# Four moves in the order of work of a convolution stage: a transpose of PE, two chains of DVE, a wait of POOL and eight weight splits

## The chip, the cores and the metric

The kernel runs on one core of a Trainium2 chip. The metric is the device time of one execution in microseconds (us); the time before is 1909.35 us, the median of three runs.

## What is computed

The reference is two blocks on 16 images of 128 channels and 32 x 32 pixels. Each block has a convolution part and a mixture-of-experts feed-forward part, and layer norms between them. Only the first convolution part is touched by the change:

```python
x = x + L0_conv(ln_channels(x))
# L0_conv: pooled = mean(x); h = silu(pooled @ w1.T + b1); probs = softmax(h @ w2.T + b2)
#   two of four experts per image, each a 3x3 convolution, group norm, silu;
#   shared: a 1x1 convolution, group norm, silu
#   out = shared + sum of gate * expert
t = t + L0_ffn(ln_tokens(t))     # 16384 tokens, router over 8 experts, top 2
x = x + L1_conv(ln_channels(x))
t = t + L1_ffn(ln_tokens(t))
```

The weights of the last feed-forward part (`L1_ffn_w1`, `L1_ffn_w2`) are split into a high and a low half-precision part while the first convolution runs.

## The kernel before

The program is written by engine: each engine has its own list of instructions, in an order set by hand, and semaphores join them. An engine executes its list in order; a wait holds whatever stands behind it. PE is TensorE, DVE VectorE, ACT ScalarE, POOL GpSimd and SP the queue that starts plain loads.

The first convolution stage ("A_") is a loop over images. Each engine has an `a_step(i)`, in which it works on image i and on its neighbours: `nxt` = i + 1, `old` = i - 1, `older` = i - 2. On DVE the loop is written out (`straight`); on the others it is a hardware loop with the first and last steps written out (`sweep`).

In step i PE does the following (L842 ff.). Expert 1 of image i, first half of the pixels (`conv_half(i, 1, 0, ...)`, nine taps of three matmuls each), broken up by the transpose of the next image x (`xcm`, into the PSUM pair `tp`) after two taps, and by `group_mean(old, 2)` after four: a product with a group matrix that gives the means and variances of the group norm of the older image's second expert. Then `positions(older)`. Then the second half (`conv_half(i, 1, 1, ...)`), broken up by the transpose of `acc[old]`, the finished sum of the older image, again into `tp`; this one is called the turn. It waits for the semaphores A_acc2 (the sum is complete) and A_ntm (ACT has read x out of `tp`). Then the router's logits of `old` (`a_logits`), the transpose of `ntm` (the normalised next image, "cm"), expert 2 in two halves with small products between its taps (the product that waits for `hb` and for A_gn_read1 among them, L904), and the shared 1x1 convolution of `nxt`.

DVE (L1822 ff.) has chains of small instructions, each waiting for the one before it. `weave` interleaves chains: one instruction of the first, one of the second, and again. `group_stats(old, 2)` takes bn_stats of a convolution from PSUM and ends with L1716, for which PE's `group_mean` waits. `group_affine(old, 2)` starts with L1728, which waits for that group mean (A_gn_done2), and ends with L1745, which gives scale and bias to ACT. `token_stats` takes the statistics of the next image, eight bn_stats (L1535), eight bn_aggr, a reciprocal root. `accumulate` adds gate times expert into `acc`. `route_stats` waits for A_tok_copied, that is until ACT has copied the turned `acc` out. `direct_low` (L1459) computes the low part of one of eight chunks of 128 x 1024 weights from the high part, which ACT's `direct_high` (L1109) has written: chunks 0 to 3 at the end of ACT's step 1, chunks 4 to 7 at the end of its step 2.

ACT (L1146 ff.) has silu2 of `old` (L1144), then `normalise` of `nxt` (L1114, eight activations, writes `ntm` out of `tp`, A_ntm), then the copy of the turned `acc` (L1159), the padded copy of the normalised image (L1166), silu1, silu0 of `nxt`, and the rows of `old` (L1114 again, from `tokens`).

POOL (L672 ff.) has 16 indirect scatters of the older image's rows (L645) and then acc0: `acc[nxt] = act_o + xcm[nxt]` (L682).

Of the kernel before, what the change touches and what calls it, by code (L numbers as in the profile page):

```python
# [47 lines left out]
TAPS = 9  # L48
# [122 lines left out]
def build(nc, a, out):  # L171
# [6 lines left out]
    with ctx:  # L178
# [5 lines left out]
        def apart(eng):  # L184


            eng.sem_inc(sem("passed_waits"), 1)
# [400 lines left out]
        def _(pool_e):  # L588
# [83 lines left out]
            def a_step(i):  # L672
                scatters("A_", i + (-2), 2)
                nxt = i + 1
                if live(nxt, IMAGES):

                    pool_e.wait_ge(sem("A_silu0"), nxt.b + 1)
                    if some(nxt.b - 1):
                        pool_e.wait_ge(sem("A_logits_done"), nxt.b - 1)
                    apart(pool_e)  # L680
                    pool_e.wait_ge(sem("A_xt_done"), upto(nxt.b + 2, IMAGES))
                    pool_e.tensor_tensor(acc[nxt.u], act_o[of(0)], xcm[nxt.u], ALU.add).then_inc(sem("A_acc0"), 1)  # L682

            def rows_then_tiles(step, p, n, dst, limit, per):
# [43 lines left out]
        def _(pe):  # L728
# [113 lines left out]
            def a_step(i):  # L842
                older, old, nxt = i + (-2), i + (-1), i + 1
                regs = []
                if live(i, IMAGES):
                    pe.wait_ge(sem("A_gate_ready"), i.b + 1)
                    apart(pe)
                    regs += [pe.value_load(eidx[0:1, i.u, k:k + 1], min_val=0, max_val=EC - 1) for k in range(2)]
                    if some(i.b):
                        pe.wait_ge(sem("A_silu1"), i.b)  # L850
                    conv_half(i, 1, 0, regs, range(2))
                if live(nxt, IMAGES):
                    pe.wait_ge(sem(f"x_loaded{nxt.u}"), nxt.h * 16 + 16)
                    if some(nxt.b):
                        pe.wait_ge(sem("A_silu0"), nxt.b)
                    turn(tp, [xcm[nxt.u][:, tt * P:(tt + 1) * P] for tt in range(TPI)]).then_inc(sem("A_xt_done"), 1)
                if live(i, IMAGES):
                    conv_half(i, 1, 0, regs, range(2, 4))
                if live(old, IMAGES):
                    group_mean(old, 2)  # L860
                if live(i, IMAGES):
                    conv_half(i, 1, 0, regs, range(4, TAPS))
                if live(older, IMAGES):
                    positions("A_", older)
                if live(i, IMAGES):
                    conv_half(i, 1, 1, regs, range(7))
                if live(old, IMAGES):
                    pe.wait_ge(sem("A_acc2"), old.b + 1)
                    pe.wait_ge(sem("A_ntm"), upto(old.b + 3, IMAGES))
                    if not live(nxt, IMAGES):  # L870
                        pe.wait_ge(sem("A_silu0"), IMAGES)
                    turn(tp, [acc[old.u][:, tt * P:(tt + 1) * P] for tt in range(TPI)]).then_inc(sem("A_tok_done"), 1)
                if live(i, IMAGES):
                    conv_half(i, 1, 1, regs, range(7, TAPS)).then_inc(sem("A_conv_done1"), 1)
                if live(old, IMAGES):
                    a_logits(old)
                if isinstance(i.b, int) and i.b == 0:
                    maxima(2)
                if live(nxt, IMAGES):
                    pe.wait_ge(sem("A_ntm"), nxt.b + 1)  # L880
                    if some(nxt.b - 1):
                        pe.wait_ge(sem("A_tok_copied"), nxt.b - 1)
                    turn(tp, [ntm[:, tt, :] for tt in range(TPI)]).then_inc(sem("A_cm_done"), 1)
                if live(i, IMAGES):
                    if some(i.b):
                        pe.wait_ge(sem("A_silu2"), i.b)
                    conv_half(i, 2, 0, regs, range(3))
                if live(nxt, IMAGES):
                    pe.wait_ge(sem("A_padh_done"), nxt.b + 1)
                    if some(nxt.b - 1):  # L890
                        pe.wait_ge(sem("A_gn_read2"), nxt.b - 1)
                    pe.matmul(sm_a[0:8, 8:9], vec("rw1", 0, 8), pool[:, nxt.u, :], start=True, stop=True).then_inc(sem("A_r1_done"), 1)
                if live(i, IMAGES):
                    conv_half(i, 2, 0, regs, range(3, 5))
                    group_mean(i, 1)
                if isinstance(i.b, int) and i.b == 0:
                    spread_scales(2)
                if live(i, IMAGES):
                    conv_half(i, 2, 0, regs, range(5, 7))
                if live(nxt, IMAGES):  # L900
                    pe.wait_ge(sem("A_hb"), nxt.b + 1)
                    if some(nxt.b):
                        pe.wait_ge(sem("A_gn_read1"), nxt.b)
                    pe.matmul(sm_a[:, 16:16 + EC], hb[0:8, nxt.u, :], w2r[0:8, :], start=True, stop=True).then_inc(sem("A_r2_done"), 1)  # L904
                    pe.wait_ge(sem("A_padl_done"), nxt.b + 1)
                    conv_half(nxt, 0, 0, regs)
                    conv_half(nxt, 0, 1, regs).then_inc(sem("A_conv_done0"), 1)
                if live(i, IMAGES):
                    conv_half(i, 2, 0, regs, range(7, TAPS))
                    conv_half(i, 2, 1, regs, range(4))  # L910
                if live(nxt, IMAGES):
                    group_mean(nxt, 0)
                if live(i, IMAGES):
                    conv_half(i, 2, 1, regs, range(4, TAPS)).then_inc(sem("A_conv_done2"), 1)
# [403 lines left out]
        def _(dve):  # L1318
# [503 lines left out]
            def a_step(i):  # L1822
                older, old, nxt = i + (-2), i + (-1), i + 1
                has_older, has_old, has, has_nxt = (live(x, IMAGES) for x in (older, old, i, nxt))
                weave(has_old and group_stats(old, 2))
                if has_nxt:
                    dve.wait_ge(sem("A_xt_done"), nxt.b + 1)
                    if some(nxt.b):
                        apart(dve)
                        dve.wait_ge(sem("A_ntm"), nxt.b)  # L1830
                    apart(dve)
                weave(has_nxt and token_stats(lambda tt: tp_tok[:, tt, :], 1e-6, image_stats, sem("A_image_stats")),
                      has_old and group_affine(old, 2))
                if isinstance(i.b, int) and i.b == -1:
                    weave(late_maxima(range(5)))
                if isinstance(i.b, int) and i.b == 0:
                    weave(late_maxima(range(5, 8)))
                    late_largest()
                weave(has_old and accumulate(old, 2, 5),
                      has_older and route_place(older))  # L1840
                if isinstance(i.b, int) and 2 <= i.b <= 8:
                    weave(direct_low(range(0 if i.b == 2 else i.b - 1, i.b)))
                if isinstance(i.b, int) and i.b == IMAGES:
                    early_table(TOKENS)
                weave(has_old and route_stats("A_", old),
                      has and later(4, group_stats(i, 1)))
                if has_nxt:
                    dve.wait_ge(sem("A_padh_done"), nxt.b + 1)
                    inside = [x[nxt.u][:, 1:H + 1, 1:W + 1] for x in (pad_h, pad_l)]
                    dve.tensor_tensor(inside[1], tp.rearrange("p (h w) -> p h w", h=H), inside[0], ALU.subtract).then_inc(sem("A_padl_done"), 1)  # L1850
                    dve.wait_ge(sem("A_h8"), nxt.b + 1)
                    dve.tensor_scalar(hb[0:8, nxt.u, :], ones_f[0:8, :], h8[0:8, nxt.u, :], None, ALU.mult).then_inc(sem("A_hb"), 1)
                if isinstance(i.b, int) and i.b == 0:
                    power_steps(2)
                weave(has and group_affine(i, 1),
                      has_old and route_choose(old, 0))
                if isinstance(i.b, int) and i.b == 0:
                    late_scales()
                weave(has_nxt and group_stats(nxt, 0))
                weave(has_nxt and a_gates(nxt),  # L1860
                      has and accumulate(i, 1, 2),
                      has_nxt and later(4, group_affine(nxt, 0)))

            straight(dve, IMAGES, a_step)

# [345 lines left out]
```

## Time and profile before

| | |
|---|---|
| median of three runs | 1909.35 us |
| the profiled execution | 1909.35 us |
| its span, first to last instruction | 1907.6 us |
| mean granted TensorE clock | 0.949 |
| PE busy | 1651.6 us, 87% of the span |
| DVE busy | 1451.6 us, 76% |
| ACT busy | 1014.7 us, 53% |
| POOL busy | 1052.7 us, 55% |

The span is cut by stages: the first convolution runs up to about 600 us, and what follows it is not touched. Busy shares are means over stages. In the rows below, an idle time in brackets stands before the instruction, with the instruction that released it. A matmul's end is modelled: consecutive matmuls overlap, so the distance of their starts tells their pace.

### The profile page before, as it was taken

To read this page: it belongs to the slowest core of one execution; us is meant where nothing else is said; L and a number is where in the kernel's file an instruction comes from. 1 tells how busy PE (TensorE), PEld (TensorE's weight loads), DVE (VectorE), ACT (ScalarE), POOL (GpSimd) and SP (SyncE) were. 2 spreads that over 40 slices of the span, in tenths; PEclk is the share of its full clock that TensorE was granted. 3 is DMA by queue.
4 is the path that set the end of the run, shared out by engine and by line. 5 is a ranking of instruction groups with operands and counts; after the bars stand their busy time and mean duration, and the time that the engine had idled before them with its cause. 6 is when DMAs were issued, how large, how long until landed. Compare 5 with 4: busy or idle time off the path is not lost.

```text
span 1907.6 us, 39107 instructions
## 1 busy us (share of the span) xinstructions
PE 1651.6 (87%) x9187; PEld 930.3 (49%) x9188; DVE 1451.6 (76%) x5238; ACT 1014.7 (53%) x1725; POOL 1052.7 (55%) x1198
## 2 busy tenths in 40 slices
PE   1699999999996699999999963899989679999957
PEld 1454545454543255555555532455555444444457
DVE  5778888888887477777777756877777568888856
ACT  1436454545443477777777742465566345555524
POOL 2004565656564677777777764266665346666610
PEclk8799999999997799999999985999999979999989
DMA  9601111111112322222222204122310042222156
GB/s 271 200 12 46 45 53 48 47 53 48 52 40 67 105 79 78 79 78 80 84 80 78 67 26 123 46 75 71 90 53 26 20 115 80 79 79 70 30 143 210
DMA packets 180066, 149.09 MB, mean 78 GB/s; under 512 B 19302, under 2 KB 161822, under 8 KB 179960
## 3 DMA queue, kind: packets, MB, share of 16 engines
q1 hardware_dynamic: 153336, 98.05, 18.4%
q0 software_dynamic: 26624, 49.93, 7.8%
q14 instruction: 77, 0.63, 0.1%
q8 instruction: 29, 0.48, 0.1%
HBM read 76.00 MB, written 77.34 MB: 80 GB/s over the span
## 4 chain that ended last, share of the span: by engine, by line
PE 56%; DVE 21%; ACT 8%; issue 8%; DMA 3%; POOL 2%; ACTq 1%; SPq 1%; DVEq 0%; POOLq 0%
PE banks L782 13%; PE banks L784 13%; PE banks L783 12%; PE banks L777 9%; PE banks L997 5%; ACT work L1114 3%; ACT work L1210 2%; PE banks L1007 2%; DVE small L1535 1%; DVE small L1510 1%; DVE small L1506 1%; POOL slot_rows L645 1%; ACTq L1209 1%; DVE small L1705 1%; DVE small L1706 1%
## 5 line engine op out<-in xcount | busy, mean ns | idle before, releaser
L666 POOL DMA_INDIRECT ffn_rows<-work x448 | 486.4, 1086 | 237.3 <-issue 167.8
L645 POOL DMA_INDIRECT slot_rows<-work,small x384 | 386.2, 1006 | 280.4 <-issue 141.1
L777 PE MATMUL banks<-small,work 128*128 128x128 f32 x1216 | 176.3, 282 | 122.3 <-ACT work L1114 89.0
L1922 DVE TENSOR_TENSOR work<-work 128x512 f16<-128x512 f32 x376 | 261.4, 695 | 12.5
L782 PE MATMUL banks<-work,wb_h 128*128 128x512 f16 x648 | 247.4, 382 | 17.7 <-DVE work L1959 13.1
L784 PE MATMUL banks<-work,wb_l 128*128 128x512 f16 x648 | 247.6, 382 | 0.0
L783 PE MATMUL banks<-work,wb_h 128*128 128x512 f16 x648 | 247.5, 382 | 0.0
L1938 DVE SCALAR_TENSOR_TENSOR work<-banks,small,work 128x512 f32<-128x512 f32 x216 | 161.6, 748 | 102.7 <-ACT work L1224 102.3
L777 PEld LDWEIGHTS banks<-small,work 128*128 128x128 f32 x1216 | 142.0, 145 | 185.7 <-issue 104.2
L782 PE MATMUL banks<-work,wa_h 128*128 128x512 f16 x576 | 221.4, 384 | 6.4 <-issue 6.4
L783 PE MATMUL banks<-work,wa_h 128*128 128x512 f16 x576 | 221.1, 384 | 0.0
L784 PE MATMUL banks<-work,wa_l 128*128 128x512 f16 x576 | 221.0, 384 | 0.0
L1114 ACT ACTIVATE work<-tokens,small 128x128 f32 (+1 forms) x384 | 152.6, 481 | 107.7 <-DVE small L2051 103.1
L1224 ACT ACTIVATE work<-banks,small 128x512 f32<-128x512 f32 x216 | 148.4, 687 | 98.4 <-PE banks L784 98.2
L1246 ACT ACTIVATE work<-work 128x512 f16<-128x512 f32 x216 | 134.6, 623 | 47.1 <-DVE work L1938 47.1
L1144 ACT ACTIVATE work<-banks,small 128x1024 f32<-128x1024 f32 x48 | 57.7, 1203 | 156.0 <-DVE small L1745 156.0
L782 PE MATMUL banks<-work,wd_all 128*128 128x512 f16 x320 | 123.1, 385 | 6.4 <-issue 4.8
L783 PE MATMUL banks<-work,wd_all 128*128 128x512 f16 x320 | 122.9, 384 | 0.0
L784 PE MATMUL banks<-work,wd_all 128*128 128x512 f16 x320 | 122.8, 384 | 0.0
L682 POOL TENSOR_TENSOR work<-work 128x1024 f32<-128x1024 f32 x16 | 37.6, 2350 | 146.0 <-PE banks L777 146.0
L1230 ACT ACTIVATE work<-banks,small 128x512 f32<-128x512 f32 x160 | 102.0, 684 | 20.8 <-PE banks L784 12.1
L997 PE MATMUL banks<-work,wb_l 128*128 128x512 f16 x432 | 106.7, 388 | 4.8 <-DVE wb_l L2025 4.8
(337 smaller groups left out, 3128.1 us busy)
## 6 DMA issues: line engine op xcount, KB each, us to landing
wa_l<-slot_rows SPq DMA_DIRECT2D x112, 264.0 KB, 2.8
work<-ffn_rows SPq DMA_DIRECT2D x32, 512.0 KB, 5.3
work<-in_x SPq DMA_DIRECT2D x16, 512.0 KB, 3.3
ffn_rows<-small SPq DMA_DIRECT2D x32, 256.0 KB, 3.8
out_image<-work SPq DMA_DIRECT2D x16, 512.0 KB, 3.1
ffn_rows<-work POOLq DMA_INDIRECT x448, 2.2
slot_rows<-work,small POOLq DMA_INDIRECT x384, 2.3
slot_rows<-small SPq DMA_DIRECT2D x17, 264.0 KB, 3.2
```

What stands on the lines that cost most here:

```text
L645: pool_e.indirect_dma_start(slots, bass.IndirectOffsetOnAxis(ap=slot_i[:, row_buffer(p, i, k), tt:tt + 1], axis=0), rows[row_buffer(p, i, ...
L666: pool_e.indirect_dma_start(dst, bass.IndirectOffsetOnAxis(ap=idg[old.v][:, qq, 0:1].bitcast(I32), axis=0), yt[old.u][:, qq, :], None, bou ...
L777: last = pe.transpose(dst[:, tt * P:(tt + 1) * P], x, ident)
L782: pe.matmul(dst, wh, nh, start=start, stop=False)
L783: pe.matmul(dst, wh, nl, start=False, stop=False)
L784: return pe.matmul(dst, wl, nh, start=False, stop=stop)
L997: last = pe.matmul(pair[i.u][:, half * 512:(half + 1) * 512], diag[i.u][:, w, k, :], vpad[i.u][:, v, h0 + dy:h0 + dy + H // 2, dx:dx + W], ...
L1114: last = act.activation(dst(tt), src(tt), ACT.Identity, scale=s.rstd[:, tt:tt + 1], bias=s.bias[:, tt:tt + 1])
L1224: act.activation(sg[m], psum[:, 2 + 2 * m, :], ACT.Silu, scale=scale[:, S1:S1 + 1]).then_inc(sem(p + "silu"), 1)
L1246: act.activation(gh[i.u][:, j, :], g32[j], ACT.Copy).then_inc(sem(p + "gh_done"), 1)
L1922: dve.tensor_tensor(gl[i.u][:, j, :], g32[j], gh[i.u][:, j, :], ALU.subtract).then_inc(sem(p + "gl_done"), 1)
L1938: dve.scalar_tensor_tensor(out=g32[j], in0=psum[:, 3 + 2 * m, :], scalar=scale[:, NS + S1:NS + S1 + 1], in1=sg[m], op0=ALU.mult, op1=ALU.m ...
```

## The change

On POOL, acc0 of the next image no longer waits until PE has transposed the image after it (A_xt_done). On PE, the turn of `acc[old]` comes after five taps of the second half, not seven, and the logits follow it at once, ahead of the other taps. On DVE, the chain `group_affine(old, 2)` is named first in its `weave` and `token_stats` second. `direct_low` no longer has its chunks at images 2 to 8 (two in the first of these, then one each) in the middle of the step, but at the ends of steps 1, 2 and 3 (three, three and two chunks).

```diff
@@ gpsimd, a_step
                     pool_e.wait_ge(sem("A_silu0"), nxt.b + 1)
                     if some(nxt.b - 1):
                         pool_e.wait_ge(sem("A_logits_done"), nxt.b - 1)
-                    apart(pool_e)
-                    pool_e.wait_ge(sem("A_xt_done"), upto(nxt.b + 2, IMAGES))
                     pool_e.tensor_tensor(acc[nxt.u], act_o[of(0)], xcm[nxt.u], ALU.add).then_inc(sem("A_acc0"), 1)
@@ tensor, a_step
                 if live(i, IMAGES):
-                    conv_half(i, 1, 1, regs, range(7))
+                    conv_half(i, 1, 1, regs, range(5))
                 if live(old, IMAGES):
                     pe.wait_ge(sem("A_acc2"), old.b + 1)
                     pe.wait_ge(sem("A_ntm"), upto(old.b + 3, IMAGES))
                     if not live(nxt, IMAGES):
                         pe.wait_ge(sem("A_silu0"), IMAGES)
                     turn(tp, [acc[old.u][:, tt * P:(tt + 1) * P] for tt in range(TPI)]).then_inc(sem("A_tok_done"), 1)
+                    a_logits(old)
                 if live(i, IMAGES):
-                    conv_half(i, 1, 1, regs, range(7, TAPS)).then_inc(sem("A_conv_done1"), 1)
-                if live(old, IMAGES):
-                    a_logits(old)
+                    conv_half(i, 1, 1, regs, range(5, TAPS)).then_inc(sem("A_conv_done1"), 1)
@@ vector, a_step
-                weave(has_nxt and token_stats(lambda tt: tp_tok[:, tt, :], 1e-6, image_stats, sem("A_image_stats")),
-                      has_old and group_affine(old, 2))
+                weave(has_old and group_affine(old, 2),
+                      has_nxt and token_stats(lambda tt: tp_tok[:, tt, :], 1e-6, image_stats, sem("A_image_stats")))
...
-                if isinstance(i.b, int) and 2 <= i.b <= 8:
-                    weave(direct_low(range(0 if i.b == 2 else i.b - 1, i.b)))
...
                 weave(has_nxt and a_gates(nxt),
                       has and accumulate(i, 1, 2),
                       has_nxt and later(4, group_affine(nxt, 0)))
+                if isinstance(i.b, int) and i.b in (1, 2, 3):
+                    weave(direct_low(range(3 * i.b - 3, min(3 * i.b, 8))))
```

## Rows read from the trace of the kernel before

**Rows 1.** The page: span, busy us (share) and instructions of each engine

```profile
span 1907.6 us, 39107 instructions
PE 1651.6 (87%) x9187; PEld 930.3 (49%) x9188; DVE 1451.6 (76%) x5238; ACT 1014.7 (53%) x1725; POOL 1052.7 (55%) x1198
```

**Rows 2.** Windows of the stage: length, busy us (count), clock, DMA share, GB/s

```profile
core 0: us, PE busy (x) PEld busy (x) DVE busy (x) ACT busy (x) POOL busy (x), PEclk, DMA share, GB/s
127.60:548.15 420.55, 407.47 (x2250) 213.79 (x2250) 358.40 (x2064) 214.09 (x372) 226.73 (x205) 1.00 0.14 46
```

**Rows 3.** Timeline of PE: the turns of steps 1, 2, 4 and 14

```profile
127.60 1.07 PE L777 MATMUL banks<-small,work 128*128 128x128 f32 x8
...
161.06 1.09 PE L777 MATMUL banks<-small,work 128*128 128x128 f32 x8 [1.43 <-ACT work L1114]
...
226.96 1.04 PE L777 MATMUL banks<-small,work 128*128 128x128 f32 x8
...
548.15 1.04 PE L777 MATMUL banks<-small,work 128*128 128x128 f32 x8
```

**Rows 4.** Timeline of PE, step 11: start us, us, instruction

```profile
441.05 1.06 PE L777 MATMUL banks<-small,work 128*128 128x128 f32 x8 [0.24 <-ACT work L1144]
...
443.25 0.28 PE L826 MATMUL banks<-small 128*128 128x2 f32 x2
...
446.94 0.38 PE L782 MATMUL banks<-work,wa_h 128*128 128x512 f16 x1
...
451.55 1.04 PE L777 MATMUL banks<-small,work 128*128 128x128 f32 x8
...
461.88 0.35 PE L904 MATMUL banks<-small 8*128 8x4 f32 x2 [0.36 <-DVE small L1728]
```

**Rows 5.** Timeline of ACT, step 11: `ntm`, then silu0

```profile
448.44 2.89 ACT L1114 ACTIVATE work<-banks,small 128x128 f32<-128x128 f32 x8
...
471.80 1.20 ACT L1144 ACTIVATE work<-banks,small 128x1024 f32<-128x1024 f32 x1 [1.81 <-DVE small L1745]
```

**Rows 6.** Timeline of DVE, step 11 and the start of step 12

```profile
442.37 1.68 DVE L1535 BATCH_NORM_STATS2 small<-banks 128x6 f32<-128x128 f32 x8 [0.89 <-PE banks L777]
443.97 0.14 DVE L1728 COPY small<-banks 128x2 f32<-128x2 f32 x1
...
447.09 0.22 DVE L1745 SCALAR_TENSOR_TENSOR small<-small 128x1 f32<-128x1 f32 x1
...
471.68 0.69 DVE L1705 BATCH_NORM_STATS2 small<-banks 128x6 f32<-128x512 f32 x1
...
473.36 0.22 DVE L1716 SCALAR_TENSOR_TENSOR small<-small 128x1 f32<-128x1 f32 x1
```

**Rows 7.** Timelines of POOL, DVE and PE at the last acc0

```profile
569.92 2.37 POOL L682 TENSOR_TENSOR work<-work 128x1024 f32<-128x1024 f32 x1
...
569.97 2.35 DVE L1716 SCALAR_TENSOR_TENSOR small<-small 128x1 f32<-128x1 f32 x1
...
572.37 0.38 PE L826 MATMUL banks<-small 128*128 128x2 f32 x2 [1.52 <-DVE small L1716]
...
572.79 0.16 DVE L1728 COPY small<-banks 128x2 f32<-128x2 f32 x1 [0.48 <-PE banks L826]
```

**Rows 8.** Timeline of POOL: acc0 at the end of step 11

```profile
474.30 2.35 POOL L682 TENSOR_TENSOR work<-work 128x1024 f32<-128x1024 f32 x1 [1.00 <-PE banks L777]
```

**Rows 9.** Timelines of ACT, step 1, and DVE, step 2: silu0, direct_high, direct_low

```profile
147.61 1.20 ACT L1144 ACTIVATE work<-banks,small 128x1024 f32<-128x1024 f32 x1 [1.76 <-DVE small L1745]
...
152.89 4.25 ACT L1109 ACTIVATE wd_all<-tokens,small 128x1024 f16<-128x1024 f32 x4
...
160.97 2.47 DVE L1459 SCALAR_TENSOR_TENSOR wd_all<-tokens,small,wd_all 128x1024 f16<-128x1024 f32 x2
```

**Rows 10.** Windows, and the PE timeline, around a low granted clock

```profile
85.35 0.61 PE L782 MATMUL banks<-work,wa_h 128*128 128x512 f16 x1 [2.84 <-issue]
...
88.00:90.00 2.00, 2.00 (x14) 1.52 (x13) 0.49 (x3) 0.00 (x0) 0.66 (x1) 0.86 0.00 0
...
600.00:602.00 2.00, 0.00 (x0) 0.00 (x0) 1.72 (x11) 0.00 (x0) 0.97 (x1) 0.64 0.56 222
```

## The prediction

> **What bounds the kernel now.** I read the page first [rows 1]: TensorE (PE) is busy for 1651.6 us of 1907.6. That is a mean over stages, so I went to the stage that the diff touches, the first convolution, by the windows view [rows 2]. From 127.60 to 548.15 us, thirteen image steps, PE is busy 407 of 421 us at a granted clock of 1.00; DVE has 358, ScalarE (ACT) 214, GpSimd (POOL) 227. The reader is to see that this stage is PE's, with about 1 us of idle per step.
>
> Next the starts of the PE transposes of `acc` ("the turn", T below) [rows 3]: 226.96 to 548.15, ten steps, is 32.12 us each. In step 2 the turn began 1.43 us late, and its releaser is ACT L1114, the eight activations that write `ntm`; they also read the PSUM bank pair `tp`, which the turn overwrites.
>
> Then one steady step on three engines. PE [rows 4]: the transpose of x at 441.05, the group mean of the older image at 443.25, the second half of expert 1 from 446.94, the turn at 451.55, the router product that waits for `hb` at 461.88. Matmuls of 0.38 us start every 0.22, so the bracketed idle of 0.24 and 0.36 are gaps of about 0.41 and 0.52 us: 0.93 in all. ACT [rows 5]: after silu2, `ntm` runs from 448.44 for 2.89 us, to 451.33. The turn at 451.55 therefore has only 0.2 us to spare. DVE [rows 6]: statistics of x from 442.37, the first affine instruction L1728 at 443.97, the last (L1745, silu2's releaser) ends at 447.31. Three things hang in series: PE's group mean, DVE's affine chain, ACT's silu2 and `ntm`. PE covers them with convolution taps, and the cover is nearly exactly used up.
>
> **The PE edit.** The turn comes after 5 taps in place of 7. Seven taps take 4.61 us [rows 4], so it is asked for 1.32 us earlier. Nothing is added: the same 54 expert matmuls, 8 transposes, 8 logit products. Its wait is for A_acc2 and for `ntm`, and `ntm` has 0.2 us of slack, so this alone buys a stall of 1.1 us per step; behind it in PE's queue stand the logits, four taps, the cm transposes, everything.
>
> **The DVE order.** Before, DVE spends the time in which PE gets to the group mean on eight bn_stats (1.6 us) and L1728 follows. Now L1728 is first and DVE is in order: it stands idle until the group mean is out, and the bn_stats come after it, ahead of the second affine instruction. From group mean to L1728 takes 0.42 us in the last step [rows 7]; I take 0.35 when PE is not cold from a wait. Then bn_stats 1.7; then the rest of the chain, which was 447.31 - 443.97 = 3.34, less L1728 itself and one interleaved step, 3.0 (L1745 now leads its round); 1.13 from L1745's end, through silu2, to the first `ntm` (447.31 to 448.44); 2.89; 0.06 to the turn. Sum 9.13 us from the group mean to the turn. PE's own work between them is 3.69 (443.25 to 446.94) and 5/7 of 4.61, 3.29: 6.98. The stall is 2.15 us per step: 1.1 from the tap move, 1.0 from the order. Bounds: 1.1 if the order costs nothing, 2.6 if each hand-over is slow.
>
> **What the earlier turn gives back.** `A_tok_copied`, and so DVE's route_stats, run on the turn, not on PE's position. Two taps (1.32 us) move behind the turn, so relative to PE the DVE chain is 1.3 us ahead. That covers both gaps (0.52 waits on DVE; 0.41 on silu0, whose releaser is DVE too): minus 0.93 per step. conv_done1 becomes later by two taps and the logits, but group_stats was behind it by DVE's own work and only just meets it. From the turn to the next group mean PE had 443.25 + 32.12 - 451.55 = 23.82; less 0.93 plus 1.32 it is 24.2.
>
> **The POOL edit.** acc0 (2.35 us) no longer waits for the next x transpose. It starts when silu0 is done and the 16 scatters are out: silu0 starts at T + 20.25 (471.80 - 451.55 [rows 5]) and, with 1.20 us, ends at T + 21.45, the scatters end at 474.30 - 1.00 = 473.30 [rows 8], T + 21.75. So acc0 runs from about T + 22.0 to T + 24.35, 0.85 us earlier than now. The cost lies in what DVE does then. The last step shows it [rows 7]: there the wait was already met, acc0 ran at 569.92, and DVE's L1716, normally 0.22 us, took 2.35 and ended with acc0; PE waited 1.52 us. In the new kernel L1716 is due at T + 22.4 in every step, so it ends at T + 24.4 and PE's group mean starts at T + 24.45 in place of 24.2: 0.25 us. Bounds: 0, and 2.1 if nothing hid it. The cover is PE's x transpose and two taps, which follow silu0 by themselves. The Trainium skill (SBUF — State Buffer, Who interferes with whom) says that a DVE instruction with two SBUF inputs and a GpSimd one that reads SBUF exclude each other, the first holding the port to its end. By that rule, the trace agrees with 2.35 us in place of 0.22. By the rule alone, with no look at the cover, the sum would be 2.1 us per step. The x load is released earlier; it was not late.
>
> The new period is 24.45 + 9.13 = 33.6 us against 32.12: +1.5.
>
> **direct_low.** Before, one chunk a step for images 2 to 8 (two in the first) stood where DVE waits for `A_tok_copied`, hidden but for the first; a chunk is 1.28 us, two 2.47 [rows 9]. Removing them gains nothing on the path. Now three stand at the end of step 1, three of step 2, two of step 3, and each waits for its direct_hi, which ACT writes at the very end of the same step. silu0 at 147.61, direct_high from 152.89, 1.06 each [rows 9]: it starts 5.28 us after silu0. Step 1 waits for the third chunk: T + 20.25 + 5.28 + 3.19 + 1.28 = T + 30.0. Behind it in DVE's queue is group_stats of the older image, 1.90 us (471.68 to 473.58 [rows 6]); PE's group mean waits for that, until T + 32.0, and the turn comes 9.13 later, at T + 41.2. Step 2 needs ACT's second chunk: T + 20.25 + 5.28 + 2.12 + 1.28 + 1.95 + 9.13 = 40.0. Step 3 waits for nothing, but its two chunks meet acc0: DVE at T + 22.8, acc0 then, L1716 free at T + 25.2, the turn at T + 34.4. The three sum to 115.6 us; before, 226.96 - 127.60 = 99.36. Extra: 16.2.
>
> A PE idle of 7 us costs clock: it was 0.64 in the window from 600 us, in which PE did nothing, so the lower of its two levels (1.2 GHz, half) for most of it; and 0.86 in the window from 88 us, so back at 2.4 GHz from 88.6, after matmuls from 85.35 on [rows 10]. Some 3.2 us at half level lose 1.6 us, and the 2.15 us stall before the turn absorbs them. I book 0.
>
> **Sum.** First turn 0.9 (1.0 of the DVE order less slack); the three special steps 16.2; ten steady steps 14.8; the last image, where two taps more follow the turn, 0.3. Together 32.2 us. The profiled execution took 1909.35 us, 1.75 of it outside the span, which is also the median. So 1941.5.
>
> **Rivals.**
> 1. *The chunks cost little* (DVE finds direct_hi ready or catches up): only the +1.5 in 14 steps, 21 us: 1930. Against: the ACT rows put direct_high 5.28 us behind silu0. Chance 0.10.
> 2. *The steps are neutral*, `ntm` being ready as early as the turn asks because the affine chain starts sooner: only the waits on direct_hi, about 12 to 16: 1923. It decides if L1728 gains over 1 us; the rows give it 0.4 and then put 1.6 of bn_stats behind it. Chance 0.08.
> 3. *Faster*: the place is the turn. If nothing held it at 5 taps, PE would recover its 0.93 us in 14 steps, minus 13 us, and the first steps' chunks would have to fit within the late ACT: 1896 to 1905. It decides when `ntm` ends before T - 1.3. Chance 0.03. No change, from mixtures of this and rival 2: 0.03.
> 4. *The clock falls at every stall.* Loss of about 1.6 us, of which the path takes 1.4, in 14 steps: 1961. Against: the stall of 1.43 us in step 2 left the clock at 1.00 [rows 2, 3]. For: the new ones are 2.15. Chance 0.08.
> The forecast itself: 0.68, own range 1933 to 1950. The range, with rival 1 in and most of rivals 2 and 4 out, is 1926 to 1954. What a measurement here can tell is about 0.2%, 4 us: faster 0.03, same 0.03, slower 0.94.
>
> **What would show it.** Turns (PE L777) 33.6 us apart with 2 us of idle released by ACT L1114; steps 1 to 3 of 41, 40 and 34 us, with a PE idle of 7 to 8 us ahead of L826 in the first two and DVE idle on ACT L1109; L1716 at 2 us in most steps with little PE idle behind it; gaps at L904 and the x transpose gone; DVE idle ahead of L1728. I would be wrong if steps stay at 32.1 us, if the chunks' wait is shorter than ACT's order says, or if L1716's delay reaches PE in full.

## The result, and the profile after

The changed kernel takes 1972.82 us (median of four runs, 1970.19 to 1975.29) against 1909.09 us for the kernel before on the same chip. The ratio is 1.0339, 95% interval 1.0326 to 1.0352: 63.7 us slower, where 32 were forecast. The direction was right, the size was not: 1972.8 lies above the range, which ended at 1954.

The page of the changed kernel, against [rows 1]: a span 65.9 us longer, and 37.9 us more of PE "busy" for the same 9187 matmuls.

```profile
span 1973.5 us, 39089 instructions
PE 1689.5 (86%) x9187; PEld 947.3 (48%) x9188; DVE 1473.1 (75%) x5238; ACT 1015.7 (51%) x1725; POOL 1052.3 (53%) x1198
```

More busy time for the same work is the first hint of a slower clock. The windows view of the changed kernel, from turn to turn, answers to [rows 2, 3] (length, busy us of PE, its weight loads, DVE, ACT and POOL with counts, granted clock, DMA share, GB/s):

```profile
131.90:175.74 43.84, 35.49 (x173) 18.10 (x174) 30.77 (x163) 20.02 (x32) 2.35 (x1) 0.84 0.04 13
175.74:216.78 41.04, 33.77 (x174) 17.25 (x173) 30.71 (x161) 20.01 (x32) 19.18 (x17) 0.88 0.12 40
216.78:251.06 34.28, 31.27 (x175) 16.36 (x173) 29.51 (x160) 15.87 (x28) 19.56 (x17) 1.00 0.15 48
251.06:609.39 358.33, 337.76 (x1730) 174.11 (x1731) 286.07 (x1581) 158.58 (x280) 184.75 (x170) 0.93 0.13 44
```

So the 65.9 us of span lie here: the first turn comes 4.3 us later (131.90 for 127.60); the next three steps take 119.2 us for 99.4, 19.8 more; the ten steady steps 358.3 for 321.2, 37.1 more, at a clock of 0.93 for 1.00; after the last of these turns it is 4.7 more. Of the 4.3, 3.2 are there already at the PE transpose of x ahead of that turn (120.34 for 117.13), and in the thirteen kernels of the experiments, one profile each, that transpose falls anywhere between 117.20 and 120.80, so these 3.2 can't be put down to the change. The other 1.1 can: from that transpose to the turn it is 11.56 us for 10.47. Of the 4.7, 1.4 lie in the first 90 us behind the last turn, and 3.2 in later stages, whose length differs by 4.5 us among the other kernels.

Two steady steps on PE, the turns at 285.97 and 322.63, against [rows 4]:

```profile
285.97 1.09 PE L775 MATMUL banks<-small,work 128*128 128x128 f32 x8 [1.98 <-ACT work L1111]
286.90 2.67 PE L792 MATMUL banks<-small,work 128*128 128x8 f32 x16
...
289.42 0.59 PE L780 MATMUL banks<-work,wa_h 128*128 128x512 f16 x1
...
322.63 1.09 PE L775 MATMUL banks<-small,work 128*128 128x128 f32 x8 [2.06 <-ACT work L1111]
...
348.32 0.38 PE L824 MATMUL banks<-small 128*128 128x2 f32 x2
...
357.57 1.09 PE L775 MATMUL banks<-small,work 128*128 128x128 f32 x8 [1.97 <-ACT work L1111]
```

The stall of 2 us is there, released by `ntm`, in every steady step: forecast 2.15. But the logits (L792) take 2.67 us, and the tap matmuls behind them 0.59 to 0.63 each, not 0.38. The granted clock, microsecond by microsecond in that step (columns as above; the clock is the third number from the end):

```profile
286.00:287.00 1.00, 1.00 (x10) 1.00 (x10) 0.12 (x2) 0.00 (x0) 0.00 (x0) 1.00 0.00 0
287.00:288.00 1.00, 1.00 (x11) 1.00 (x9) 0.00 (x0) 0.73 (x1) 0.99 (x1) 0.86 0.00 0
288.00:289.00 1.00, 1.00 (x7) 1.00 (x6) 0.47 (x3) 0.29 (x1) 0.70 (x1) 0.50 0.20 68
...
294.00:295.00 1.00, 1.00 (x7) 0.73 (x6) 0.27 (x1) 0.00 (x0) 0.69 (x2) 0.72 0.09 30
295.00:296.00 1.00, 1.00 (x9) 0.68 (x7) 1.00 (x3) 0.40 (x1) 0.69 (x2) 1.00 0.12 38
```

It falls to its lower level (1.2 GHz) at 287.7 us, not in the idle but in the middle of the logit products, and is back at 294.6, 6.8 us later; in the step after, 3.4 us later. Steps alternate between 36.7 and 34.9 us. Before, no steady step had this.

POOL and DVE at the end of the step, the answer to [rows 7], now in a steady step:

```profile
345.88 2.36 POOL L680 TENSOR_TENSOR work<-work 128x1024 f32<-128x1024 f32 x1 [1.06 <-ACT work L1141]
...
346.51 1.75 DVE L1713 SCALAR_TENSOR_TENSOR small<-small 128x1 f32<-128x1 f32 x1
...
348.74 0.16 DVE L1725 COPY small<-banks 128x2 f32<-128x2 f32 x1 [0.47 <-PE banks L824]
```

L1713 (L1716 before) is an operation on one column, and it ends with acc0, as forecast; PE comes to the group mean (L824) without a wait. And the chunks at the end of step 1, DVE and PE:

```profile
160.21 3.67 DVE L1456 SCALAR_TENSOR_TENSOR wd_all<-tokens,small,wd_all 128x1024 f16<-128x1024 f32 x3 [6.47 <-ACT wd_all L1106]
...
165.88 0.58 PE L824 MATMUL banks<-small 128*128 128x2 f32 x2 [8.35 <-DVE small L1713]
```

### The profile page after: what moved, and what is told of

Read it like the earlier page. It is cut to its first block, busy times and chain, and to the rows that moved or that the text cites. A ratio compares the mean times of both kernels' runs of the same rounds, so it can differ in the third digit from the quotient of the medians.

```text
span 1973.5 us, 39089 instructions
## 1 busy us (share of the span) xinstructions
PE 1689.5 (86%) x9187; PEld 947.3 (48%) x9188; DVE 1473.1 (75%) x5238; ACT 1015.7 (51%) x1725; POOL 1052.3 (53%) x1198
## 4 chain that ended last, share of the span: by engine, by line
PE 64%; DVE 14%; ACT 8%; issue 6%; DMA 3%; POOL 2%; ACTq 1%; SPq 1%; DVEq 0%; POOLq 0%
PE banks L780 15%; PE banks L781 15%; PE banks L782 14%; PE banks L775 10%; PE banks L994 5%; ACT work L1111 5%; ACT work L1207 2%; PE banks L1004 2%; PE banks L792 1%; DVE small L1532 1%; POOL slot_rows L645 1%; DMA wb_h<-ffn_rows 1%; DVE small L1507 1%; ACTq L1206 1%; DVE small L1503 1%
## 5 line engine op out<-in xcount | busy, mean ns | idle before, releaser
L1919 DVE TENSOR_TENSOR work<-work 128x512 f16<-128x512 f32 x376 | 261.4, 695 | 12.6
L780 PE MATMUL banks<-work,wa_h 128*128 128x512 f16 x576 | 233.2, 405 | 2.8 <-issue 2.8
L781 PE MATMUL banks<-work,wa_h 128*128 128x512 f16 x576 | 232.7, 404 | 0.0
L782 PE MATMUL banks<-work,wa_l 128*128 128x512 f16 x576 | 231.6, 402 | 0.0
L680 POOL TENSOR_TENSOR work<-work 128x1024 f32<-128x1024 f32 x16 | 37.9, 2368 | 162.9 <-ACT work L1141 162.9
L1227 ACT ACTIVATE work<-banks,small 128x512 f32<-128x512 f32 x160 | 102.1, 685 | 20.2 <-PE banks L782 11.5
```

Source lines behind the costliest of these rows:

```text
L780: pe.matmul(dst, wh, nh, start=start, stop=False)
L781: pe.matmul(dst, wh, nl, start=False, stop=False)
L782: return pe.matmul(dst, wl, nh, start=False, stop=stop)
L1919: dve.tensor_tensor(gl[i.u][:, j, :], g32[j], gh[i.u][:, j, :], ALU.subtract).then_inc(sem(p + "gl_done"), 1)
```

## Experiments: one part undone

All ratios below are to the kernel before on the same chip; a price in us is the ratio less one, times 1910, by which the changed kernel's own is 65. The first four kernels are the changed one with one part put back.

**u1: the logits last again, the turn after five taps.**

```diff
                     turn(tp, [...]).then_inc(sem("A_tok_done"), 1)
-                    a_logits(old)
                 if live(i, IMAGES):
                     conv_half(i, 1, 1, regs, range(5, TAPS)).then_inc(sem("A_conv_done1"), 1)
+                if live(old, IMAGES):
+                    a_logits(old)
```

> The changed kernel with one thing undone: the logits stand behind the last four taps again, the turn stays after five. Theory 1 (the granted clock falls because the 2 us stall, the transposes and the 16 narrow logit matmuls follow each other with no taps between): the stall stays about 2.1 us, the clock is 1.00 in nearly all steady steps, a step takes 33.5 us in place of 35.8, and the kernel takes about 1945 us (1938 to 1952). Rival (the stall alone takes the clock down): steps stay at 35.8 us with stretches at 0.50, the kernel at 1965 to 1973.

Measured: 1952.2 us, ratio 1.0205 (1.0188 to 1.0222), 39 us slower than before: 26 of the 65 are gone. The stall is still 2 us. Its ten steady steps:

```profile
249.33:589.62 340.29, 318.26 (x1730) 167.61 (x1731) 285.70 (x1581) 158.58 (x280) 186.21 (x170) 0.98 0.14 46
```

Seven of the ten took 33.2 to 33.7 us at 1.00 (the prediction's 33.6), three 34.9 to 35.4 at 0.95. Theory 1 has most of it, though the time ends just above its range. In the other three the clock fell at the end of the 2 us stall or within 0.3 us of the turn's start, before taps or logits had a part in it. Here it falls at 384.0, the turn being at 383.78:

```profile
383.78:384.78 1.00, 1.00 (x6) 1.00 (x7) 0.08 (x1) 0.00 (x0) 0.04 (x1) 0.62 0.00 0
```

So the stall can do it without the logits, only less often: three steps of ten, where the changed kernel has ten of ten.

**u2: the whole PE edit undone** (`range(7)`, `range(7, TAPS)`, logits last; acc0, DVE order and chunks as changed).

> The changed kernel with the whole PE edit undone: turn after seven taps, logits last. Theory 1: the stall before the turn is 0.8 to 1.0 us, the clock stays at 1.00, a steady step takes 32.2 to 32.6 us, and what is left is the waits of the first three steps: 1909 + 17 + 10 x 0.3 = 1929 us (1924 to 1935). Rival (any stall in that place takes the clock down, or acc0 costs its 2 us in full): steps over 33.5 us, 1945 or more.

Measured: 1947.84 us, ratio 1.0185 (1.0168 to 1.0202), 35 us: 30 of the 65 are gone. The time and the step of 33.5 us are the rival's. Its first reason is out, for the clock is 1.00 in the steady steps and the stall 0.7 us; of its second, acc0, the runs below show 0.5 us per step.

```profile
251.03:585.74 334.71, 317.71 (x1731) 163.30 (x1731) 287.16 (x1581) 158.48 (x280) 185.26 (x170) 1.00 0.14 47
```

Later or earlier turn, the step is as long. So the step is not PE's work plus its stalls. It is a loop: turn, DVE's chain, silu0, acc0, L1714 behind it, group mean, affine chain, silu2, `ntm`, turn. Its first part follows the turn, wherever PE stands in its own work: silu0 starts 20.3, 20.2, 20.3 and 20.4 us after the turn in the kernel before, u2, u1 and b5 (below), whether the turn comes after five taps or seven. Here is the rest on POOL, DVE and PE, for the turns at 351.58 and 385.08:

```profile
373.28 2.39 POOL L680 TENSOR_TENSOR work<-work 128x1024 f32<-128x1024 f32 x1
...
373.34 2.36 DVE L1714 SCALAR_TENSOR_TENSOR small<-small 128x1 f32<-128x1 f32 x1
...
375.75 0.38 PE L824 MATMUL banks<-small 128*128 128x2 f32 x2 [0.26 <-DVE small L1714]
...
385.08 1.09 PE L775 MATMUL banks<-small,work 128*128 128x128 f32 x8 [0.76 <-ACT work L1112]
```

The group mean comes 24.2 us after the turn and the next turn 9.3 after that.

**u3: the DVE order undone** (`token_stats` first in the weave again).

> The changed kernel with the DVE order undone. The stall before the turn should be 1.0 us shorter, 1.1 us. Theory 1 leaves open whether 1.1 us of stall with the transposes and logits behind it still takes the clock down: if not, a step takes 32.6 us and the kernel 1933 us (1928 to 1938); if it does, in every step, 34.3 us or more and 1950 to 1960. The rival that the stall alone decides says clock 1.00, since 1.43 us left it there before.

Measured: 1959.68 us, ratio 1.0252 (1.0235 to 1.0269), 48 us. The stall is 1.6 us, not 1.1, and with the logits behind it the clock falls in seven of ten steps (34.5 to 36.3 us); three have 1.00 and 33.2 to 33.4. The first branch is out. That even the clean steps have 33.3 in place of 32.6 is acc0 again: it holds L1713, and here the eight bn_stats stand behind it.

**u4: direct_low back in the middle of steps 2 to 8.**

> The changed kernel with direct_low back in the middle of steps 2 to 8. The PE idles of 8.35 and 7.27 us before the group mean go, steps 1 to 3 take about 35 to 37 us like the others: 14 to 20 us less than the changed kernel, 1953 to 1959 us. If the chunks' wait was mostly hidden, it stays above 1965. The steady steps stay at 35.8 us with the clock falling in each.

Measured: 1963.57 us, ratio 1.0267 (1.025 to 1.0284), 51 us. By the ratios 14 of the 65 are gone, the low end of what was expected; the time itself lies above the 1953 to 1959. The three first steps took 109.1 us in place of 119.2, 10.1 less; the steady ones stay long. Each of them takes about the 35 to 37 us expected (36.9, 37.0 and 35.2), for stall and clock lengthen them too.

## Experiments: one part alone

These are the kernel before with one part of the change.

**b1: acc0 does not wait.**

```diff
-                    apart(pool_e)
-                    pool_e.wait_ge(sem("A_xt_done"), upto(nxt.b + 2, IMAGES))
                     pool_e.tensor_tensor(acc[nxt.u], act_o[of(0)], xcm[nxt.u], ALU.add).then_inc(sem("A_acc0"), 1)
```

> The kernel before with the POOL edit alone: acc0 does not wait for the next x transpose. Theory 1, as the two runs with a part undone have it: in every step DVE's last group_stats instruction stands behind acc0, for about 2.2 us in place of 0.2; the eight bn_stats come after it, and the whole chain to the turn with them. A step takes about 33.3 us, 1.2 more, and the kernel 1.2 x 13 = 16 us more, 1926 (1921 to 1930), clock 1.00. Rival (what the prediction had: the cost is 0.25 us per step, the rest is covered): 1915 at most.

Measured: 1923.01 us, ratio 1.0066 (1.0049 to 1.0083), 12.6 us, as theory 1 had it. A step takes 33.1 us, 1.0 more, clock 1.00. POOL's acc0 and DVE's L1714 start together, and DVE has L1714 for 2.35 us and only then the bn_stats of x:

```profile
384.30 2.37 POOL L680 TENSOR_TENSOR work<-work 128x1024 f32<-128x1024 f32 x1
...
384.34 2.35 DVE L1714 SCALAR_TENSOR_TENSOR small<-small 128x1 f32<-128x1 f32 x1
386.62 1.67 DVE L1533 BATCH_NORM_STATS2 small<-banks 128x6 f32<-128x128 f32 x8
```

The bn_stats begin 2.49 us after the x transpose (384.13), before 1.32 (441.05 to 442.37 [rows 4, 6]). The Trainium skill (SBUF — State Buffer, Who interferes with whom) calls the pair of ports that DVE shares with GpSimd an exclusive lock, which a DVE instruction with two SBUF inputs and a GpSimd one that reads SBUF both need. The trace agrees, also for a DVE instruction of one column. The wait that was removed had put acc0 (474.30 to 476.65 [rows 8]) beside the bn_stats, which read PSUM and keep their length; the kernel before:

```profile
474.47 1.68 DVE L1535 BATCH_NORM_STATS2 small<-banks 128x6 f32<-128x128 f32 x8 [0.89 <-PE banks L777]
```

One of b1's ten steady steps is its own control. There the scatters ended later and acc0 started 1.24 us behind L1714:

```profile
417.50 0.22 DVE L1714 SCALAR_TENSOR_TENSOR small<-small 128x1 f32<-128x1 f32 x1
418.61 1.68 DVE L1533 BATCH_NORM_STATS2 small<-banks 128x6 f32<-128x128 f32 x8 [0.89 <-PE banks L775]
418.74 2.36 POOL L680 TENSOR_TENSOR work<-work 128x1024 f32<-128x1024 f32 x1
```

L1714 has its 0.22 us, the bn_stats come 1.32 us after the transpose, and that step takes 32.17 us, as before.

**b2: the PE edit alone.**

> The kernel before with the PE edit alone (turn after five taps, logits at once). Stall before the turn about 1.2 us, no POOL or DVE delay. Theory 1 with the clock: if a stall of 1.2 us with the transposes and the logits behind it takes the clock down in some steps, the kernel takes 1920 to 1945 us and the granted clock is below 1.00 in those steps; if not, 1909 to 1915. The first prediction's terms give 32.35 us per step, 1912.

Measured: 1926.64 us, ratio 1.0083 (1.0066 to 1.01), 15.9 us.

```profile
234.20:568.52 334.32, 324.04 (x1730) 169.55 (x1731) 276.77 (x1585) 158.58 (x280) 186.53 (x170) 0.96 0.14 47
```

The stall is 1.0 us. A step with the clock low:

```profile
299.98 1.09 PE L777 MATMUL banks<-small,work 128*128 128x128 f32 x8 [1.06 <-ACT work L1113]
...
299.98:335.27 35.29, 34.32 (x174) 18.02 (x174) 28.13 (x160) 15.86 (x28) 18.19 (x17) 0.90 0.14 46
```

Three of the ten steps have 32.1 to 32.2 us at 1.00, as before, one more 32.4; the others 33.7 to 35.4 at 0.95 or 0.90. With the clock at 1.00 the steps are as long as before: what the edit costs in the steady steps is the clock.

**b3: the DVE order alone.**

> The kernel before with the DVE order alone. The loop from group mean to turn is 9.2 us in place of 8.3; the turn gets a stall of about 0.9 us, the DVE chain runs ahead of PE by as much and the two gaps (0.9 us) behind it close. Theory 1: neutral, 1905 to 1914 us. Rival (each 1.0 us of delay is paid): 1922.

Measured: 1922.43 us, ratio 1.0056 (1.0039 to 1.0073), 10.7 us: the rival's 1922, the delay is paid. A step takes 33.0 us, at 1.00. DVE stands idle until the group mean is out, and the turn comes 9.15 us after it (forecast 9.13):

```profile
388.55 0.28 PE L826 MATMUL banks<-small 128*128 128x2 f32 x2
...
388.87 0.16 DVE L1728 COPY small<-banks 128x2 f32<-128x2 f32 x1 [2.08 <-PE banks L826]
...
397.70 1.09 PE L777 MATMUL banks<-small,work 128*128 128x128 f32 x8 [0.68 <-ACT work L1114]
```

**b4: the chunks alone.**

> The kernel before with the move of direct_low alone. PE idles of 7 to 8 us before the group mean of steps 2 and 3, with the clock at half for 3 to 5 us after each; steps 1 and 2 about 41 us. Theory 1: plus 16 to 20 us, 1925 to 1930. Against the 9 us that undoing it in the changed kernel gave back: if that is its price here too, 1918, and it is the steps of the changed kernel that hid half of it.

Measured: 1930.03 us, ratio 1.0103 (1.0086 to 1.012), 19.7 us. The three first steps take 118.2 us (99.4 before) and PE idles 8.4 us before the group mean of step 2; the steady steps have 32.15.

```profile
128.68:246.87 118.19, 98.95 (x519) 50.36 (x519) 90.66 (x484) 55.88 (x92) 39.78 (x35) 0.93 0.10 33
```

**b5: the turn after five taps, logits last.**

> The kernel before with the turn after five taps and the logits still last. Theory 1 (the loop from turn to turn over POOL, DVE and ACT takes 32.1 us whatever PE does; the PE edit costs only through the clock, and the clock falls because transposes and logits follow the stall): the turn idles 1.0 us, the clock stays at 1.00 in the steady steps, 32.1 us per step, 1908 to 1913 us. Rival (the 1 us stall or the earlier turn costs by itself): as with the whole PE edit, 1920 to 1930.

Measured: 1913.94 us, ratio 1.0014 (1.0005 to 1.0024), 2.7 us.

```profile
227.30:548.87 321.57, 311.30 (x1731) 165.59 (x1731) 276.06 (x1585) 158.47 (x280) 187.60 (x170) 1.00 0.15 49
```

The stall is the same 1.0 us as in b2 (0.96 to 1.06), the step 32.16 us, and the clock never falls, not even behind the stalls of 2.67 and 2.79 us in steps 2 and 3. The two gaps of [rows 4], ahead of the x transpose and of L904, are gone.

```profile
161.35 1.09 PE L777 MATMUL banks<-small,work 128*128 128x128 f32 x8 [2.67 <-ACT work L1114]
...
161.35:195.20 33.85, 31.06 (x174) 16.55 (x174) 29.32 (x161) 19.88 (x32) 18.61 (x17) 1.00 0.15 49
```

**b6: the logits at once behind the turn, which stays after seven taps.**

> The kernel before with the turn after seven taps and the logits at once behind it. Theory 1: with no stall ahead of the turn in the steady steps the clock stays at 1.00 there, 32.1 us per step; it may fall in steps 2 and 3, where the turn idles 1.4 us: 1908 to 1916. Rival (the logits behind the transposes take the clock down by themselves): clock 0.95 or lower in most steps, 1925 or more.

Measured: 1912.86 us, ratio 1.0004 (0.9995 to 1.0014). No change in the steady steps, where PE does not wait for the turn. In step 2 it has the same late turn as the kernel before has in [rows 3], and this pair is the cleanest witness (step 3 repeats it: a stall of 1.50 us in both, the clock 0.95 here and 1.00 before). The logits follow at once, and the clock falls; before, they came two taps later, and it stayed at 1.00:

```profile
161.94 1.09 PE L777 MATMUL banks<-small,work 128*128 128x128 f32 x8 [1.44 <-ACT work L1113]
162.87 1.85 PE L794 MATMUL banks<-small,work 128*128 128x8 f32 x16
```

Its step 2 in the windows view:

```profile
161.94:196.11 34.17, 32.67 (x174) 17.27 (x174) 29.46 (x162) 19.88 (x32) 18.93 (x17) 0.95 0.15 48
```

The same stretch of the kernel before:

```profile
161.06:194.90 33.84, 31.51 (x173) 16.39 (x174) 29.23 (x162) 19.88 (x32) 18.59 (x17) 1.00 0.15 49
```

## Experiments: towards a better version

If the step is the loop, shortening the loop must shorten it, and the four chunks of direct_high in a row must be what makes steps 1 and 2 long.

**c1: direct_high spread over four steps.**

```diff
-                if isinstance(i.b, int) and i.b == 1:
-                    direct_high(range(4))
-                if isinstance(i.b, int) and i.b == 2:
-                    direct_high(range(4, 8))
-            sweep(act, IMAGES, a_step, peeled=2)
+                if isinstance(i.b, int) and 1 <= i.b <= 4:
+                    direct_high(range(2 * i.b - 2, 2 * i.b))
+            sweep(act, IMAGES, a_step, peeled=3)
```

> The kernel before with ACT's direct_high spread: two chunks at the end of each of steps 1 to 4 in place of four in steps 1 and 2. ACT has about 2.2 us free before the next silu2, two chunks take 2.1. Steps 1 and 2, now 33.5 and 33.8 us, should come down to 32.2 to 32.4: minus 3 us, 1906. If the code loading of the longer unrolled part costs, no change.

Measured: 1909.3 us against 1911.8, ratio 0.9985 (0.9976 to 0.9994), about the 3 us forecast. The three first steps take 95.7 us for 99.4.

```profile
128.52:224.19 95.67, 93.88 (x519) 49.38 (x520) 83.81 (x480) 53.69 (x90) 39.49 (x35) 1.00 0.13 40
```

**c2: the loop shortened.** The turn comes after five taps with the logits last, as in b5, and:

```diff
@@ gpsimd, a_step: acc0 of image i, ahead of the scatters
-                scatters("A_", i + (-2), 2)
-                nxt = i + 1
-                if live(nxt, IMAGES):
-                    pool_e.wait_ge(sem("A_silu0"), nxt.b + 1)
...
+                older = i + (-2)
+                if live(i, IMAGES):
+                    if live(older, IMAGES):
+                        pool_e.wait_ge(sem("A_slots_known"), older.b + 1)
+                    pool_e.wait_ge(sem("A_silu0"), i.b + 1)
...
+                    pool_e.tensor_tensor(acc[i.u], act_o[of(0)], xcm[i.u], ALU.add).then_inc(sem("A_acc0"), 1)
+                scatters("A_", older, 2)
@@ tensor, a_step
-                    conv_half(i, 1, 0, regs, range(2, 4))
-                if live(old, IMAGES):
                     group_mean(old, 2)
                 if live(i, IMAGES):
-                    conv_half(i, 1, 0, regs, range(4, TAPS))
+                    conv_half(i, 1, 0, regs, range(2, TAPS))
@@ vector, a_step: affine first, and token_stats yields after each two bn_stats
+                weave(has_old and group_affine(old, 2),
+                      has_nxt and token_stats(..., sem("A_image_stats"), 2))
```

> The kernel before with the loop from turn to turn shortened: group mean of the older image directly behind the x transpose, affine chain first and the bn_stats two at a time between its steps, acc0 moved to the start of POOL's step (when DVE has just given out the slots and waits for ACT), turn after five taps, logits last. Theory 1 (the steady step is this loop, 32.1 us, not PE's work of 31.3): steps of 31.4 to 31.6 us, 8 to 10 us less in all, 1900 to 1903. If PE's own work or another wait bounds the step, no change; if acc0 in its new place holds DVE or the scatters, slower.

Measured: 1913.31 us, ratio 1.0017 (1.0008 to 1.0026): slower as a whole, where 1900 to 1903 were forecast, yet the steady steps take 31.6 us, as the loop has it.

```profile
131.09:234.18 103.09, 95.23 (x520) 50.25 (x520) 86.48 (x473) 55.64 (x92) 39.87 (x34) 0.98 0.10 32
234.18:550.43 316.25, 311.55 (x1730) 164.89 (x1731) 277.46 (x1586) 158.57 (x280) 187.51 (x170) 1.00 0.16 51
```

**c3: both.**

> The kernel before with both: direct_high spread over steps 1 to 4 and the shortened loop. Theory 1 (the step is the loop over DVE and ACT): the steady steps stay at 31.6 us, and steps 1 to 3, 33.7, 36.4 and 33.0 us with the short loop alone, come down to 31.6 to 32.3, since the four chunks of ACT in a row were what made them long: 8 us less than the short loop alone, 5 to 8 us less than the kernel before, ratio 0.996 to 0.9975. Rival (the short loop's first steps are long for another reason, or two chunks no longer fit in ACT's gap): no better than the spread alone, ratio 0.9985 or more.

Measured: 1909.57 us against 1910.08, ratio 0.999 (0.9981 to 0.9999). This is short of what was expected. The first three steps take 100.2 us, 2.9 less than in c2 and 4.5 more than in c1. Most of that is in step 2 (35.8 us, 31.9 in c1), and the trace shows a meeting there: acc0, in its new place, runs beside two chunks of `direct_low`, which also have two SBUF inputs.

```profile
163.13 4.57 DVE L1454 SCALAR_TENSOR_TENSOR wd_all<-tokens,small,wd_all 128x1024 f16<-128x1024 f32 x2
163.46 3.15 POOL L680 TENSOR_TENSOR work<-work 128x1024 f32<-128x1024 f32 x1 [41.69 <-DVE small L1695]
```

The two chunks take 4.57 us for 2.47 [rows 9], in c2 as well. That is 2.1 of the 3.8 us by which step 2 is longer; no run tries it apart.

The ten steady steps take 317.5 us, 3.7 less than before. In the profile two things take it back. The first turn is 3.3 us later, 2.6 of them ahead of the change's reach, as said of the changed kernel. After the last turn c3 has 1361.0 us (1909.6 - 548.6) and the kernel before 1359.5: the scatters that now stand behind an acc0 there end 2.4 us later, and the last turn of the stage, which waits for them by way of ACT and DVE, comes 2.4 us later too (read from the two traces, not tried apart; some of it is made good in later stages). c1 and c3 are each a shade faster than the kernel before; their intervals overlap, so neither is shown to be the better.

## Why the prediction missed

- **The direction, the stall before the turn, the lines released: right.** 2.15 us forecast, 1.97 to 2.08 measured; the group mean to the turn 9.13, measured 9.15 (b3) and 9.3 (u2).
- **What bounds the stage: misread.** The prediction took the stage to be PE's. b5 closes both of PE's gaps, as forecast, and the step is still 32.16 us: PE spends what it gains there waiting before the turn. The step was a loop of 32.1 us with 0.2 us of slack on PE's side. The idle in front of the turn is where the loop is waited for, not what it costs.
- **The steady step without the clock: right, nearly term by term.** 33.6 us forecast; 33.2 to 33.7 in the clean steps of u1. The tap move was booked at 1.1 less 0.93 of gaps closed, 0.17 net, and costs 0.04 per step (b5); the DVE order at 1.0, and costs 0.9 (b3); acc0 at 0.25, and costs about 0.5 together with the order (u2 against b3). Where in one step of u2 acc0 and L1714 missed each other, the step took 33.0, as in b3.
- **acc0 behind its cover: held in the changed order, not in the old one.** PE's wait for L1714 is 0.24 to 0.28 us in u1 and u2, as booked. In the old order (b1) the bn_stats of x stand behind L1716 and ahead of the rest of the affine chain, and there acc0 costs 1.0 us per step. The prediction did not price the parts alone.
- **The chunks: 16.2 us forecast, 19.8 measured in the changed kernel's three steps, 18.8 in b4's.** Steps of 43.8, 41.0 and 34.3 for 41.2, 40.0 and 34.4. The mechanism held (DVE idle 6.47 us on direct_high, PE 8.35). The 3.6 us too few are nearly all the clock, booked at 0. In step 1 it fell behind the first turn's stall of 2.37 us, and silu0 came 21.9 us after the turn, not 20.25. In steps 1 and 2 it fell again in the idle before the group mean, and the turn came 9.86 and 9.79 us after it, not 9.13; nothing absorbed that.
- **The clock: the step that made the number wrong.** The sum had it at 1.00 in steady steps, and rival 4, which had it fall, got 0.08 and a price of 20 us. It measured 22 us: 37.1 in the ten steps less the 14.8 booked for them (35.8 us per step, 33.6 in u1's clean ones). Rival 4's own mechanism, a fall at every stall, is not what the runs show either (b5). The evidence I leaned on, the 1.43 us stall that left the clock at 1.00, was true but had two taps between the turn and the logits. The edit that took these away was written off with "nothing is added". b2 against b5 prices it alone at 13 us, u1 gives back 26 in the changed kernel, and b6 shows that without a stall it is free. The tap move alone costs 2.7 us and the logits alone 0.8; undoing both gives back 30 of the 65.
- **The rest of the miss.** The start was booked at 0.9 us and measured 4.3, the end at 0.3 and measured 4.7. Of these, 1.1 and 1.4 are the change's as far as the traces tell.
- **Sums.** The four parts alone cost 12.6, 15.9, 10.7 and 19.7 us, 59 together, against 65 for the whole. That is near, but not because they are independent: the clock's loss grows from 13 us to 22 or more, acc0 and the order share theirs, and of the chunks' 18.8 us in b4 only 10.1 come back in u4.
- Two readings in the prediction were off and changed nothing in its sum: acc0 was to start 0.75 us earlier, not 0.85 (474.30 - 451.55 is 22.75), and the eight logit products are 16 matmuls on PE.

Open is why the lower clock lasts 3.4 us in one step and 6.8 in the next (in the changed kernel the long ones begin 1.6 to 1.8 us behind the turn's start, the short ones 2.4 to 2.7), why the same edit spares some steps, and why three stalls of 2.0 us in u1 took the clock down where those of 2.67 and 2.79 us in b5 did not.

## What to carry to other kernels

An idle time says where a loop is waited for, not what it costs: follow the chain from one repeat of an instruction to its next before pricing a move, and give each part of a change its own line in that loop. A wait that seems idle may be a placement: look at what the other engine does in the time it moves the instruction to. And do not judge a stall on TensorE by its length alone; look at what PE does right behind it, and keep dense matmuls there rather than transposes and narrow products.

## What the runs showed of the hardware

- The granted clock fell behind idle times of only 1.0 us, if 8 transposes (0.9 us) and 16 products of 8 columns (1.7 us) followed at once: in six of ten steady steps of b2. With four taps (2.6 us) between transposes and products it stayed at 1.00 behind idles of 1.0 to 2.8 us (b5), but fell in three steps of ten behind idles of 2.0 us (u1).
- In the steady steps of b2 and the changed kernel it fell 1.6 to 3.0 us after the transposes had begun, while PE was busy; in the three of u1 at the end of the idle or within 0.3 us of the first transpose. While it was low the taps' matmuls took 0.59 to 0.63 us for 0.38.
- A DVE instruction on one column, with two SBUF inputs, took 2.35 us for 0.22 beside a POOL addition of 2.35 us, and 0.22 where the addition started 1.24 us behind it (b1). Two of 1024 columns took 4.57 us for 2.47 beside such an addition, which took 3.15 (c3). Eight bn_stats from PSUM beside it kept their 1.68 us.
